# Eight-core attention, memory and BitLinear layer: other times and engines for loads, one more staging buffer, rounding on ScalarE

**Profiler page.** One profiled execution on the slowest core, in us unless ns is written; L12 is line 12 of the kernel. 1 busy time (PEld: TensorE's weight loads), 2 busy tenths in 40 slices (PEclk: granted clock), 3 DMA queues, 4 the chain that ended last, 5 costly groups with the idle time before them and its releaser, 6 DMA issues.

```text
span 2082.4 us, 28496 instructions; the slowest of 8 cores (2023.7 to 2082.4 us)
## 1 busy us (share of the span) xinstructions
PE 1874.5 (90%) x10044; PEld 966.7 (46%) x10044; DVE 1038.2 (50%) x1574; ACT 443.1 (21%) x727; POOL 97.4 (5%) x186
## 2 busy tenths in 40 slices
PE   5899999999559999993899999999999988859998
PEld 1334347667245765761444444444444333324443
DVE  1136764566326666541246654443666767742222
ACT  1233223344214444441200000000222111110000
POOL 3000000000000000011000000001000000000000
PEclk9999999999779999997999999999999999979999
DMA  9938764878997877879499977667658888783211
GB/s 158 168 80 226 234 200 86 163 154 145 90 91 149 165 159 151 168 165 129 82 218 254 238 192 181 156 159 148 236 152 228 202 223 217 197 261 98 81 41 41
DMA packets 301750, 337.58 MB, mean 162 GB/s; under 512 B 229163, under 2 KB 245676, under 8 KB 293804
## 3 DMA queue, kind: packets, MB, share of 16 engines
q1 hardware_dynamic: 276428, 214.09, 44.8%
q0 software_dynamic: 25184, 121.66, 28.3%
HBM read 323.13 MB, written 37.75 MB: 173 GB/s over the span
## 4 chain that ended last, share of the span: by engine, by line
PE 64%; DMA 19%; DVE 7%; issue 4%; ACT 3%; SPq 2%; DVEq 0%; POOL 0%; ACTq 0%; POOLq 0%
PE ps_all L654 21%; PE ps_all L808 10%; PE ps_all L623 9%; PE ps_all L613 8%; PE ps_all L594 8%; DMA wst<-wdnB 7%; DMA pt<-pp 5%; PE ps_all L690 3%; PE ps_all L672 3%; DMA sigd<-sig 2%; DVE tout L990 2%; DMA xTb<-xB 2%; DMA yb<-x_own 2%; DVE tnb L987 1%; ACT pp L870 1%
## 5 line engine op out<-in xcount | busy, mean ns | idle before, releaser
L654 PE MATMUL ps_all<-mem,sigT 128*128 128x512 bf16 x2048 | 447.4, 380 | 8.7 <-DMA sigT<-sigd 6.9
L654 PEld LDWEIGHTS ps_all<-mem,sigT 128*128 128x128 bf16 x2048 | 199.8, 98 | 248.6 <-issue 12.4
L997 DVE TENSOR_REDUCE nmax<-ps_all 128x1 f32<-128x256 f32 (+7 forms) x128 | 173.7, 1357 | 269.4 <-PE ps_all L675 245.9
L594 PE MATMUL ps_all<-xTb,wq 128*128 128x512 bf16 x1024 | 245.8, 395 | 23.8 <-DMA xTb<-xB 22.6
L794 PE MATMUL ps_all<-wup,xqT 128*128 128x512 fp8e4 x1024 | 232.7, 388 | 31.6 <-DVE r L1123 31.6
L623 PE MATMUL ps_all<-vw,xTb 128*128 128x256 bf16 x2048 | 235.8, 274 | 23.4 <-ACT vv L846 23.4
L808 PE MATMUL ps_all<-wdn,rqT 128*128 128x512 fp8e4 x1024 | 222.6, 381 | 23.3 <-DMA wdn<-wdn 23.3
L613 PE MATMUL ps_all<-xTb,kw 128*128 128x512 bf16 x1024 | 231.1, 380 | 3.4 <-ACT vv L846 3.4
L623 PEld LDWEIGHTS ps_all<-vw,xTb 128*128 128x128 bf16 x2048 | 199.9, 98 | 52.3 <-issue 24.4
L870 ACT ACTIVATE pp<-ps_all,nmax 128x256 bf16<-128x256 f32 (+7 forms) x128 | 155.9, 1218 | 196.6 <-DVE nmax L997 99.3
L794 PEld LDWEIGHTS ps_all<-wup,xqT 128*128 128x128 bf16 x1024 | 100.1, 99 | 164.1 <-issue 53.7
(11 more groups left out here) (124 smaller groups left out, 1173.1 us busy)
## 6 DMA issues: line engine op xcount, KB each, us to landing
swst<-wupB SPq DMA_DIRECT2D x64, 512.0 KB, 4.7
wst<-wupB SPq DMA_DIRECT2D x64, 512.0 KB, 4.8
mem<-memB POOLq DMA_DIRECT2D x64, 512.0 KB, 15.3
swdn<-wdnB SPq DMA_DIRECT2D x64, 512.0 KB, 10.4
wst<-wdnB SPq DMA_DIRECT2D x64, 512.0 KB, 4.7
wq<-wqB POOLq DMA_DIRECT2D x16, 512.0 KB, 48.3
xTb<-xB POOLq DMA_DIRECT2D x16, 512.0 KB, 54.8
kw<-wkB POOLq DMA_DIRECT2D x8, 1024.0 KB, 10.9
```

The lines of the kernel that those rows point to most:

```text
L594: mm = t.matmul(ps[n % 4][:, 0:CH], wq[oc][:, dc * 128:(dc + 1) * 128], xTb[:, lc * 8192 + dc * CH: lc * 8192 + (dc + 1) * CH], start=(dc ...
L654: mm = t.matmul(dst[:, 0:CH], sigT[:, dc * OWN + ss * 128: dc * OWN + (ss + 1) * 128], memt[mem_slot(k)][:, dc * CH:(dc + 1) * CH], start= ...
L997: v.tensor_reduce(nmax[:, c:c + 1], scores(step), AX.X, ALU.max, negate=True).then_inc(mx_v, 1)
```

**Starting point.**

| what | value |
|---|---|
| time, median of 3 runs | 2086.06 us (2066.03 to 2095.47) |
| profiled execution, time | 2084.03 us |
| its span on the slowest core (core 0) | 2082.4 us |
| spans of the eight cores | 2023.7 to 2082.4 us |
| TensorE, matmuls busy | 1874.5 us (90%) |
| VectorE busy | 1038.2 us (50%) |
| ScalarE busy | 443.1 us (21%) |
| chain that ended last, by engine | TensorE 64%, DMA 19%, VectorE 7% |
| chain, DMA by line | `wst<-wdnB` 7%, `pt<-pp` 5%, `sigd<-sig` 2% |
| landing of a `kw` load, median | 10.9 us |

**Task.**

```python
def attention(x, w_q, w_k, w_v, w_o, gate, memories, memory_norms):
    q, k, v = x @ w_q.T, x @ w_k.T, x @ w_v.T
    sigma = elu(q) + 1.0
    a_mem = einsum('bsd,mde->mbse', sigma, memories)          # 4 memories
    raw = einsum('bsd,md->mbs', sigma, memory_norms)
    w = softmax(raw.mean(-1), axis=0)
    mem_out = einsum('mbse,mb->bse', a_mem / clip(raw, 1e-6)[..., None], w)
    local_out = causal_attention(q, k, v)                      # 16 heads of 128
    g = sigmoid(gate)
    return (g * mem_out + (1.0 - g) * local_out) @ w_o.T

def bitlinear(x, w):      # rows to 8-bit integers, weights to -1, 0, 1 (times scales)
    return act_quant(x) @ weight_quant(w).T

x = layernorm(x + attention(x, ...))
h = bitlinear(x, w_up)                                         # 2048 -> 4096
x = layernorm(x + bitlinear(square(relu(h)), w_down))          # 4096 -> 2048
```

**Modification.** The three sigma buffers become six. Each `kw` and `vw` load also waits until a given number of row steps has been scored. The pieces get three source buffers instead of two, 40 instead of 48 of them lie in attention (ended by step 91 instead of 107), and 24 instead of 16 in the memories. The return of sigma moves from GpSimd's queue to SyncE's, between the transposes of the last pair, and the first memory's load is spread over that pair. The rounding of the squared up values moves from VectorE (one operation) to ScalarE (two), seven PSUM banks instead of six serve the last three stages, and the second and third column blocks of the down weights swap their buffers and the order of their loads.

```diff
-NA, NM, NP = 48, 64, 128
+NA, NM, NP = 40, 64, 128
 def pieces_a(step):
-    return max(0, min(NA, (step - PIECE_STEP + 1) * NA // 98))
+    return max(0, min(NA, (step - PIECE_STEP + 1) * NA // 82))
...
-        sig = [tile("sig%d" % i, 128, CH, BF16, 184320 + 1024 * i) for i in range(3)]
+        sig = [tile("sig%d" % i, 128, CH, BF16, 163840 + 1024 * i) for i in range(6)]
...
-        wdn = [tile("wdn%d" % u, 128, NCI * CH, F8, at) for u, at in enumerate((65536, 81920, 114688, 98304))]
+        wdn = [tile("wdn%d" % u, 128, NCI * CH, F8, at) for u, at in enumerate((65536, 114688, 81920, 98304))]
...
-            return 2 + c % 6
+            return 1 + c % 7
...
+            def first_memory(dq):
+                g.wait_ge(wt_st[0], 16 * (NA // 2))
+                g.wait_ge(wt_st[1], 16 * (NA // 2))
+                g.dma_start(memt[mem_slot(0)][:, dq * 2048:(dq + 1) * 2048],
+                            memB.ap()[0:128, dq * 2048:(dq + 1) * 2048]).then_inc(mem_in[mem_slot(0)], 16)
...
             for p in range(NPAIR):
                 if p:
                     g.wait_ge(ac_mm, CELL["k", p - 1, 7] + 1)
+                    g.wait_ge(s_mm, 16 * p - 12)
                 else:
                     g.wait_ge(q_mm, 32 + 4)
                 g.dma_start(kw[:], wkB.ap()[p * 128:(p + 1) * 128, :]).then_inc(k_in, 16)
+                if p == NPAIR - 1:
+                    first_memory(0)
                 if p:
                     g.wait_ge(ac_mm, CELL["v", p - 1, 15] + 1)
+                    g.wait_ge(s_mm, 16 * p - 4)
                 else:
                     g.wait_ge(q_mm, 32 + 8)
                 g.dma_start(vw[:], wvB.ap()[p * 128:(p + 1) * 128, :]).then_inc(v_in, 16)
...
             g.wait_ge(cell_mm, UP + 48)
-            made(NM + 24)
-            g.dma_start(wdn[1][:, 0:8192], wdn8.ap()[128:256, 0:8192]).then_inc(wd_in[1], 16)
+            made(NM + 40)
+            g.dma_start(wdn[2][:, 0:8192], wdn8.ap()[256:384, 0:8192]).then_inc(wd_in[2], 16)
             made(NP)
-            g.dma_start(wdn[2][:], wdn8.ap()[256:384, :]).then_inc(wd_in[2], 16)
+            g.dma_start(wdn[1][:], wdn8.ap()[128:256, :]).then_inc(wd_in[1], 16)
             g.wait_ge(x2_st[0], 64)
             g.wait_ge(x2_st[1], 64)
             g.wait_ge(cell_mm, DN)
-            g.dma_start(wdn[1][:, 8192:16384], wdn8.ap()[128:256, 8192:16384]).then_inc(wd_in[1], 16)
+            g.dma_start(wdn[2][:, 8192:16384], wdn8.ap()[256:384, 8192:16384]).then_inc(wd_in[2], 16)
...
             for step in range(NSTEP + 1):
                 if step:
                     turn(step - 1)
+                if step == LAST_PAIR + 1:
+                    for i in range(6):
+                        sy.wait_ge(sig_st[i], 16 * len(range(i, NQ, 6)))
+                    sy.wait_ge(ac_mm, CELL["k", 7, 7] + 1)
+                    sigma(range(0, 4))
...
                 while stored < pieces_a(step):
                     store(stored)
-                    if stored + 2 < NA:
-                        fetch(stored + 2)
+                    if stored + 3 < NA:
+                        fetch(stored + 3)
                     stored += 1
...
                     if n >= 2:
                         s.wait_ge(rq_v, n - 1)
...
+                    s.wait_ge(sq_s, n + 1)
+                    sset(s.activation(sq[half][:], sq[half][:], AF.Identity, bias=magc[:, 0:1]))
+                    if n >= 2:
+                        s.wait_ge(rt_in[half], 16 * (n // 2))
+                    else:
+                        s.wait_ge(xt_in, 128)
+                    s.activation(rq[half][:], sq[half][:], AF.Identity, bias=magn[:, 0:1]).then_inc(rq_v, 1)
...
-                v.wait_ge(wt_in[i % 2], 16 * (i // 2 + 1))
+                v.wait_ge(wt_in[i % 3], 16 * (i // 3 + 1))
...
-            def r_whole(ss, k):
-                n = 4 * ss + k
-                v.wait_ge(sq_s, n + 1)
...
-                v.tensor_scalar(rq[n % 2][:], sq[n % 2][:], MAGIC, MAGIC, ALU.add, ALU.subtract).then_inc(rq_v, 1)
```

More of the change, by code:

```diff
@@ L183, in build_program @@
         staging = []
[L184 to L189, removed]
+        for name, sources, late in (("a", (188416, 192512, 196608), 200704), ("m", (163840, 167936, 204800), 172032),
+                                    ("u", (114688, 118784, 122880), 126976)):
+            staging.append(([tile("wst%s%d" % (name, i), 128, 1024, F32, at) for i, at in enumerate(sources)],
+                            tile("tnb" + name, 128, 1024, BF16, late),
+                            [tile("tout%s%d" % (name, i), 128, 1024, F8, late + 2048 + 1024 * i) for i in range(2)]))
         swdn = [tile("swdn%d" % i, 128, 1024, F32, at) for i, at in enumerate((73728, 77824, 176128, 180224))]
@@ L209, in build_program @@
         magc = tile("magc", 128, 1, F32, 208896)
+        magn = tile("magn", 128, 1, F32, 208960)
         sw4 = tile("sw4", 128, 4, F32, 208928)
@@ L250, in build_program @@
             sem(n) for n in ("q_mm", "q_cp", "q_ev", "q_relu", "q_exp", "raw_mm", "raw_v"))
-        sig_st = [sem("sig_st%d" % i) for i in range(3)]
+        sig_st = [sem("sig_st%d" % i) for i in range(6)]
         s_mm, mx_v, p_s, n_v = (sem(n) for n in ("s_mm", "mx_v", "p_s", "n_v"))
@@ L264, in build_program @@
         t_mm, t_ev = sem("t_mm"), sem("t_ev")
-        wt_in, wt_st = [sem("wt_in0"), sem("wt_in1")], [sem("wt_st0"), sem("wt_st1")]
+        wt_in, wt_st = [sem("wt_in%d" % i) for i in range(3)], [sem("wt_st0"), sem("wt_st1")]
         th_v = sem("th_v")
@@ L335, in chunk, with memory @@
                                 ).then_inc(x_in[lc] if lc else x0_in[dq], 16)
+            def first_memory(dq):
[3 more added lines that the diff above has]
+                            memB.ap()[0:128, dq * 2048:(dq + 1) * 2048]).then_inc(mem_in[mem_slot(0)], 16)
+            def memory(k):
+                for dq in range(4):
+                    g.dma_start(memt[mem_slot(k)][:, dq * 2048:(dq + 1) * 2048],
+                                memB.ap()[k * 128:(k + 1) * 128, dq * 2048:(dq + 1) * 2048]
+                                ).then_inc(mem_in[mem_slot(k)], 16)
             def query_weights(oc):
@@ L361, in pool_program @@
                 g.dma_start(vw[:], wvB.ap()[p * 128:(p + 1) * 128, :]).then_inc(v_in, 16)
[L364 to L385, removed]
-            g.wait_ge(ac_mm, CELL["v", 7, 15] + 1)
[L387 to L391, removed]
+            first_memory(1)
+            g.wait_ge(s_mm, LAST_PAIR + 4)
+            first_memory(2)
+            first_memory(3)
+            g.wait_ge(ac_mm, CELL["v", 7, 15] + 1)
+            g.wait_ge(s_mm, LAST_PAIR + 12)
+            memory(1)
+            g.wait_ge(ac_mm, CELL["o", 63, 0] + 1)
+            for k in range(2, 16):
+                if k >= 5:
                     g.wait_ge(m_mm, 8 * (k - 4))
@@ L476, in sync_program @@
                 sy.wait_ge(q_ev, n + 1)
-                sy.dma_start(sigd.ap()[oc * 128:(oc + 1) * 128, lc * 256:(lc + 1) * 256], own_half(sig[n % 3][:])
-                             ).then_inc(sig_st[n % 3], 16)
+                sy.dma_start(sigd.ap()[oc * 128:(oc + 1) * 128, lc * 256:(lc + 1) * 256], own_half(sig[n % 6][:])
+                             ).then_inc(sig_st[n % 6], 16)
                 if n >= 20:
@@ L489, in fetch @@
                 kept, given, row, col = piece(i)
-                sy.dma_start(stage_of(i)[0][i % 2][:], given.ap()[row * 128:(row + 1) * 128, col:col + 1024]
-                             ).then_inc(wt_in[i % 2], 16)
+                sy.dma_start(stage_of(i)[0][i % 3][:], given.ap()[row * 128:(row + 1) * 128, col:col + 1024]
+                             ).then_inc(wt_in[i % 3], 16)
             def store(i):
@@ L508, in turn, with sigma @@
                              ).then_inc(pt_in[step % 4], 16)
+            def sigma(dcs):
+                for dc in dcs:
+                    sy.dma_start(sigT[:, dc * OWN:(dc + 1) * OWN], sigd.ap()[dc * 128:(dc + 1) * 128, :]
+                                 ).then_inc(sig_in, 16)
             stored = 0
@@ L513, in sync_program @@
                     turn(step - 1)
+                if step == LAST_PAIR + 1:
[3 more added lines that the diff above has]
+                    sigma(range(0, 4))
+                if step == LAST_PAIR + 3:
+                    sigma(range(8, 12))
+                if step == LAST_PAIR + 5:
+                    sy.wait_ge(ac_mm, CELL["o", 55, 0] + 1)
+                    sigma(range(12, 16))
+                if step == LAST_PAIR + 9:
+                    sy.wait_ge(ac_mm, CELL["v", 7, 15] + 1)
+                    sigma(range(4, 8))
                 if step == THR_STEP:
                     sy.wait_ge(sw_red, 64)
-                    fetch(0)
-                    fetch(1)
+                    for i in range(3):
+                        fetch(i)
                 while stored < pieces_a(step):
                     store(stored)
-                    if stored + 2 < NA:
-                        fetch(stored + 2)
```

(53 more changed lines are left out.)

**After the run.** New time over old: 0.9567, so faster.

The changed kernel took 1993.34 us (median of four runs, 1990.57 to 2226.31), the kernel before, on the same chip, 2090.76 us (2066.03 to 2150.31); the ratio is 0.9567 with a 95% interval of 0.9455 to 0.9679.

A forecast was written before the change was run, and what follows sets the result against it. TensorE was taken to set the time, with only its idle time and the low clock after it recoverable: 50 us (up projection, down weights) + 40 (attention) + 3 (queries) = 93 us, so 1993 us, between 1940 and 2045.

The forecast's parts named there:

- 50 us in the up and down projections: Up projection and down weights: 25 of 31.6 us, 17 of 23.3 us and 8 us of low clock come back.
- 40 us in attention: Attention: later casting loads, no pieces in the last pair and sigma off GpSimd's queue give 40 of 98 us.
- 3 us in the queries: First stage: six sigma buffers give 3 us, since loads of x also bind there.
- the two main mechanisms: Up projection: a third source buffer hides most of the fetch; attention: later loads and moved transfers spread the DMA traffic.
- 98 us: Attention: 54.7 us for late transposes, 23.4 us for values behind one, and 20 us of low clock.
- That last step: Attention: only some pair boundaries stall and loads have fewer steps until needed, so 40 of 98 us are counted on.
- both of its slow stretches: Attention, where transposes arrive late: all DMA engines full at 93 and 134 GB/s, clock 0.87 and 0.81.
- 25 us of waiting and 8 us of low clock forecast: Up projection: third buffer and rounding on ScalarE recover 25 of 31.6 us waiting for banks; 8 us of clock estimated.
- The step that gave rounding on ScalarE a share: Up projection: VectorE carries 20.6 us of rounding, ScalarE has room for it; counted within the 25 of 31.6 us.
- 17 of 23.3 us forecast: Down weights: the second block is loaded whole before the up projection ends, saving 17 of TensorE's 23.3 us wait.
- The case that the forecast set against itself: Attention: DMA engines stay full, delayed loads land late, seven boundaries at 8 us each undo the 50 us; slower 0.03.
- Its 2092 us: Whole kernel: about 2092 us if late keys and values take back the up projection's 50 us and more.

**Why the prediction was right, and which of its terms were off.**

The forecast was 1993 us, from 50 us in the up and down projections, 40 us in attention and 3 us in the queries. The time was 1993.34 us, but the terms were not those: on the slowest cores of the two profiles 30.7, 70.0 and 7.9 us, and 19.3 us lost in the memories, which the forecast left out. The direction and the two main mechanisms were right; that the sum is met within a microsecond is luck, since errors of 30 and 5 us one way and of 19 us twice the other way nearly cancelled. The main cause of the outcome lies in attention: the loads on GpSimd's queue no longer run into the transposes of the wide blocks. Their later starts alone, put into the kernel before, brought attention from 704.0 to 667.7 us on the median core, where the whole change gives 664.5 us. The second cause is that the up projection no longer waits for fetched pieces: it took 228.2 us, and 265.1 us without the third source buffer.

*Attention: 40 us forecast, 70.0 us measured.* The forecast put late transposes and the low clock behind them at 98 us, took it that spread traffic gives part of that back, and let more than half of the stalls stay. That last step was the one sized wrongly. No wait for late transposes or values stayed on any core, and all eight finished attention within 661.9 to 665.7 us. The slowest core is the one with the most stalls, so it gains most; the median core gained 39.5 us. Against the gain stands a longer wait for sigma in the last pair, 17.9 to 21.3 us over the cores instead of 4.7 to 7.7 us. (The forecast also called the DMA engines full in both of its slow stretches; in the second their share was 0.89.)

What brings the transposes in on time is the moment at which the loads on GpSimd's queue start. Counted in the traces of all eight cores, 112 loads of `kw` and `vw` had transposes beside them. In the kernel before, the slowest of these transposes landed after 21.6 to 38.8 us at 13 loads and within 15.3 us at the others; in the changed kernel the loads meet only narrower blocks, and every such transpose landed within 12.4 us. With the two waits taken out of the changed kernel alone, 14 of the 112 were slow again (16.7 to 36.1 us), the slowest core spent 699.7 us in attention, and the kernel took 2010.4 us. The median core lost only 10.3 us by that, and 10.4 us when the memory loads alone were put back early. So no single part carries the whole gain in the changed kernel. But with the waits on GpSimd's queue alone put into the kernel before (the two on scored steps, and the later memory loads), attention and memories together fell from 1124.7 to 1099.7 us on the median core, as far as with the whole change (1100.4 us).

The Trainium skill, page "DMA: Bandwidth & Descriptors", section "Queues, rings and completion order", says that each DMA engine takes turns between the queues that have work, a packet at a time. By that rule the two would only share: two wide transposes of 4.3 us each and about 10.9 us of load, an estimate of 20 us at most. The trace agrees for 99 of the 112 meetings before the change and not for the 13 bad ones. Why some meetings end so is open. The Trainium skill, page "DMA: Bandwidth & Descriptors", section "Rules for kernel authors", says that a transpose next to ordinary DMAs needs nothing; it says so in a row about transposes that spoil each other's results, not about time. For its time a transpose needs distance here, by those numbers.

*Memories: nothing forecast, 19.3 us lost.* The change also delays the memory tiles behind the first, which its description leaves out and for which the forecast had no term: the second waits until 124 row steps are scored, the others for the last output of attention. They then arrive in one bunch and hold up other fetches: VectorE waited 35.4 us for pieces of the down weights whose sizes it sums there (4.7 us before), TensorE 14.4 us for blocks to turn, with a clock of 0.91 from 1000 to 1100 us. With these loads put back as they were, the memories took 421.1 us instead of 435.9 us, attention 674.9 us instead of 664.5 us, and the kernel 1988.1 us. This delay was no gain.

*Up projection: 25 us of waiting and 8 us of low clock forecast, 26.8 us measured.* The wait for emptied banks fell by 17.2 us on the slowest core, from 31.6 to 14.4 us, and on the median core from 32 to 4.7 us; the same 1024 matmuls were busy 232.7 us before and 223.1 us after. The third buffer did it: with two, VectorE waited 63.5 us for pieces and the stage was back at 265.1 us, the kernel at 2020.7 us. The step that gave rounding on ScalarE a share was wrong: with the rounding back on VectorE the stage took 231.1 us, 2.9 us more than with the whole change. What held TensorE was VectorE's waiting for pieces, and taking work off VectorE left that wait. The 14.4 us that stayed on the slowest core are almost all one wait of 14.0 us, where a load of the down weights on GpSimd's queue ran into a transpose that then held SyncE's queue for 19.73 us: the stall of attention, at a place where the change put nothing apart.

*Down weights: 17 of 23.3 us forecast, 5.2 us measured.* The forecast took it that the second block would be loaded before the up projection ends; this step failed. The chain of work after, around the end of the up projection (start us, us, what), shows why it was not:

```profile
1754.65 1.72 DMA wdn<-toutu
1756.89 9.83 DMA wdn<-wdn
1766.86 3.14 PE ps_all L824 x7
```

This load needs the last stored piece, and the faster TensorE had finished the stage at 1741.7 us, ahead of VectorE's last piece, made at 1753.3 us; VectorE had waited 36.0 us for its stores in the stage. On the other cores the wait for this load was 15.1 to 18.8 us. The wait for the load turned into a wait for the pieces.

*Queries: 3 us forecast, 7.9 us measured.* With three sigma buffers again the queries took 282.5 us, with six 271.7 us (medians of the cores). That run also had six banks instead of seven, which act only in later stages.

The case that the forecast set against itself, delayed loads that land after they are due, did not occur: the loads have fewer steps left, but land within 14.1 us instead of up to 38.3 us. (Its 2092 us leave the 3 us of the queries out; by the forecast's own terms it ends at 2089 us.)

In the last pair of the kernel before transposes were late too (31.9 us of waiting on core 0). Putting the memory loads alone back into the changed kernel brought a collision there back on all eight cores: the slowest transpose held SyncE's queue for 23.0 to 24.4 us instead of 7.4 to 9.8 us. TensorE's wait then carries the name of sigma, whose last loads stand behind these transposes (30.4 to 32.3 us of waiting).

Open: with the waits alone in the kernel before, TensorE still waited 4.5 to 21.8 us for transposes of the last pair. Whether the return of sigma on SyncE's queue or the earlier end of the pieces freed these was not tried alone. Nor is it shown why sigma is awaited longer in the changed kernel.

**What to carry to other kernels.**

Look in the timeline for what starts within a microsecond of a transfer that takes several times its usual time, and move the start of the one that has slack: with eight cores, a stall that hits only some of them still sets the time. When a wait changes its name, look at what stands ahead of the awaited transfer in its queue: it can be the same stall. Where an engine that empties banks also waits for fetched data, look first at whether it is busy or waiting: here a third buffer was worth 36.9 us of a stage, and taking 20.6 us of work off the engine 2.9 us. A load that is delayed meets what runs later: add up the next stage as well before the delay is counted as a gain.

**What the runs showed of the hardware that was not expected.**

A transpose of the widest blocks that lands after 4.3 us alone mostly landed after 9 to 15 us beside a casting load of 1 MB, but at 13 of 112 such loads after 21.6 to 38.8 us, and the load then landed after up to 38.3 us instead of 10.9 us (the median of its kind). The same came beside a load of 2 MB without a cast and beside eight casting loads of 512 KB in a row: a transpose held SyncE's queue for 19 to 24 us, where the usual is 1 to 2 us. In such a stretch the DMA engines show a share of 1.05 while they move 93 GB/s, where the same stretch of the changed kernel moves 151 GB/s with 0.72: a full share does not mean many bytes. Which boundaries stall differs from core to core: with the two waits taken out of the changed kernel, TensorE waited 14.6 to 34.7 us on four of the eight cores and 2.3 to 4.8 us on the other four.
